# A recurrent sublayer re-cut from two halves of 512 tokens into four groups of 256 tokens

**Profile.** How to read it: one execution, slowest core, us unless ns; L and a number is a source line. 1 busy time by engine, 2 the same in 40 slices (tenths; PEclk the granted TensorE clock), 3 DMA queues, 4 the chain that set the end, 5 groups by cost and what they waited for, 6 DMA issues and landing times. The chain is left out here.

```text
span 344.1 us, 6189 instructions
## 1 busy us (share of the span) xinstructions
PE 251.0 (73%) x2106; PEld 143.7 (42%) x2106; DVE 239.2 (70%) x470; ACT 195.2 (57%) x295; POOL 84.1 (24%) x118
## 2 busy tenths in 40 slices
PE   0593395899476785328188989798979889878995
PEld 0442353545253372305023444344434434335994
DVE  5699955396971488890386787787778788745664
ACT  2495468545468954116100675675667787786453
POOL 7939600002200000300724132232223440010000
PEclk9999589899658869555655698999899999999999
DMA  7920000018050000000011111111101011000011
GB/s 238 400 73 1 0 2 1 0 67 301 0 170 0 2 1 15 0 0 0 24 48 40 36 30 57 26 55 27 54 24 54 24 43 41 2 0 2 17 46 63
DMA packets 14895, 17.06 MB, mean 50 GB/s; under 512 B 2568, under 2 KB 12824, under 8 KB 14872
## 3 DMA queue, kind: packets, MB, share of 16 engines
q1 hardware_dynamic: 14872, 16.75, 15.2%
HBM read 10.30 MB, written 1.05 MB: 33 GB/s over the span
## 5 line engine op out<-in xcount | busy, mean ns | idle before, releaser
L1140 DVE TENSOR_REDUCE mx<-ps 128x2 f16<-128x512 f32 x128 | 82.0, 686 | 22.8 <-PE ps L1528 22.3
L763 ACT ACTIVATE xc<-ps 128x1024 f32<-128x1024 f32 x64 | 63.7, 1026 | 26.1 <-PE ps L1542 26.0
L1528 PE MATMUL ps<-xpp 32*128 32x256 f16 x256 | 38.5, 299 | 12.2 <-DVE mx L1140 7.3
L1555 PE MATMUL ps<-xc,dtt 128*32 128x256 f32 x512 | 37.7, 406 | 0.1
L1528 PEld LDWEIGHTS ps<-xpp 32*128 32x128 f16 x256 | 11.7, 96 | 40.9 <-DVE mx L1140 22.4
L1451 PE MATMUL ps<-xmw,attqk 128*64 128x256 f32 x64 | 20.8, 455 | 8.5 <-DVE taps L1052 5.6
L1328 PE MATMUL ps<-W,xq 128*128 128x512 bf16 x96 | 24.6, 406 | 1.0 <-ACT xq L577 1.0
L1542 PE MATMUL ps<-xpp 32*128 32x256 f16 x256 | 24.3, 282 | 0.2 <-ACT xc L763 0.2
L1052 DVE TENSOR_TENSOR taps<-ps,ropet 128x512 f32<-128x512 f32 x16 | 11.0, 687 | 18.4 <-POOL taps L461 10.3
L471 POOL TENSOR_TENSOR xpp<-taps,xpp 128x256 f16<-128x256 f32 x16 | 10.7, 671 | 45.7 <-ACT xpp L738 45.7
L1413 PE MATMUL ps<-xpp,taps 128*128 128x512 f32 x48 | 21.3, 594 | 0.4 <-DVE xpp L930 0.4
(11 more groups left out here) (165 smaller groups left out, 542.6 us busy)
## 6 DMA issues: line engine op xcount, KB each, us to landing
xpp<-xpp SPq DMA_DIRECT2D x96, 32.0 KB, 1.9
W<-w_x SPq DMA_DIRECT2D x1, 2048.0 KB, 12.6
W<-w_gate SPq DMA_DIRECT2D x1, 2048.0 KB, 8.8
X<-x_in SPq DMA_DIRECT2D x2, 512.0 KB, 4.6
W<-w_dt SPq DMA_DIRECT2D x1, 1024.0 KB, 8.0
W<-w_lin SPq DMA_DIRECT2D x1, 1024.0 KB, 11.3
X<-ctx_in SPq DMA_DIRECT2D x1, 1024.0 KB, 5.5
taps<-X SPq DMA_DIRECT2D x8, 128.0 KB, 2.0
```

Of the source, the lines that this page charges most:

```text
L763: act.activation(pt[2 * (u % 2) + q], ps[:, 2 + 2 * q:4 + 2 * q, :], ACT.Exp).then_inc(e_ok, 1)
L1140: dve.tensor_reduce(mx[b][:, hg, :, 2 * pair + e], ps[:, e, :].rearrange("p (q k) -> p q k", q=2), AX, ALU.max, negate=True).then_inc(s_re ...
L1528: last = pe.matmul(ps[:, e, q * D:(q + 1) * D], qst[slot][head, b, hg, q * P:(q + 1) * P], kst[slot][head, b, hg, :], start=True, stop=True)
L1555: last = pe.matmul(ps[32 * g:32 * g + 32, 6, hg * D:(hg + 1) * D], vst[slot][:, b, k, GRP * hg + g, :], pt[2 * (u % 2) + g // 2][:, g % 2, ...
```

**Starting point.**

- time, median of 3 runs: 343.5 us (343.45 to 349.65)
- the profiled execution's own time: 345.97 us
- span of the profiled execution: 344.1 us
- TensorE / VectorE / ScalarE / GpSimd busy: 251.0 / 239.2 / 195.2 / 84.1 us
- TensorE's mean granted clock: 0.856 of full

**Task.**

```python
h = rmsnorm(x, norm_w)
xp = bitlinear(h, input_proj_w)                       # 256 -> 512 channels
xc = depthwise_conv1d(xp, conv_w, conv_b, d_conv // 2)[:, :T]
A = -softplus(A_log)
dt = clip(softplus(bitlinear(xc, dt_proj_w)), 0.001, 1.0)
bc = bitlinear(xc, x_proj_w)
b_t, c_t = clip(bc[..., :inner], -5, 5), clip(bc[..., inner:], -5, 5)
alpha = exp(clip(dt * A, -10, 0))
prefix = cumprod(alpha, axis=1)                       # along the 64 tokens of a sequence
g = dt * b_t / prefix_shift                           # prefix, one token earlier
y = silu(nan_to_num(prefix * cumsum(g, axis=1) * tanh(c_t)))
out = residual + bitlinear(y, out_proj_w)
```

**Change tried.** The half becomes a group of 256 tokens, two tiles, and there are four. The dt and b products of a group use PSUM banks 4 and 5, the channel-row transposes, the c product and the transposed scan result banks 6 and 7, so that groups at different stages hold different banks; the tiles for decay, scan input, prefix and scan result have a copy for each of two groups. Each engine's program is rewritten so that steps of three groups alternate. ScalarE's copies of dt and b are gone: VectorE clips straight from PSUM, in units of the integer product, with limits divided by the scales (`lim`, worked out for each group beside the largest magnitude), and the scales go into the exponential and into the product of b and dt. The scan steps keep their size, now 256 tokens by 2 x 128 channels. For the second half of the tokens two of four channel tiles of the convolution move from TensorE to VectorE, as they were already in the first half. The ScalarE table is switched twice more. The `high` steps of the first q and k tile move ahead of the last group's tanh and rounding. The rounding of the last two weights on GpSimd is cut into pieces of 512 columns. The diff is cut: of the lines taken out only the two copies are shown, since the old functions and programs stand in the listing above.

```diff
+NG = 4
+GT = NT // NG
+GN = TOK // NG
+GB = GN // T
...
-            def read_dt(h, i):
-                act.wait_ge(dt_full, CT * h + i + 1)
-                if h:
-                    act.wait_ge(u_ok, CT * h)
-                act.activation(dtt[:, i], ps[:, 4 + i, :], ACT.Copy, scale=sxw[:, h, 0, i:i + 1]).then_inc(dt_read, 1)
...
-            def read_b(h, i):
-                act.wait_ge(b_full, CT * h + i + 1)
-                act.activation(bb[:, i], ps[:, 4 + i, :], ACT.Copy, scale=sxw[:, h, 1, i:i + 1]).then_inc(b_read, 1)
...
+            def quantise_x(g):
+                for i in range(GT):
+                    rounded_x(g, i)
+                for i in range(GT):
+                    act.wait_ge(xb_full, GT * g + i + 1)
+                    integers(g, i, 4 + i, xq_ok)
+
+            def exp_dt(g, i):
+                h, t = g // 2, GT * (g % 2) + i
+                act.wait_ge(dcl_ok, GT * g + i + 1)
+                d = dtt[:, GT * (g % 2) + i]
+                act.activation(d, d, ACT.Exp, scale=sxw[:, h, 0, t:t + 1]).then_inc(exp_ok, 1)
+
+            def ln_dt(g, i):
+                act.wait_ge(exp_ok, GT * g + i + 1)
+                d = dtt[:, GT * (g % 2) + i]
+                act.activation(d, d, ACT.Ln, bias=ones[:, 0:1]).then_inc(dt_ok, 1)
+
+            def softplus(g):
+                exp_dt(g, 0)
+                exp_dt(g, 1)
+                ln_dt(g, 0)
+                ln_dt(g, 1)
...
+            def decay(g, ct):
+                act.wait_ge(dtT_full, 2 * g + ct // 2 + 1)
+                if g > 1:
+                    act.wait_ge(hm_ok, 2 * (g - 1))
+                act.activation(al[:, g % 2, ct, :, 1:TS],
+                               ps[:, 6 + ct // 2, (ct % 2) * GN:(ct % 2 + 1) * GN].rearrange("p (b t) -> p b t", t=T),
+                               ACT.Exp, scale=negA[:, ct:ct + 1]).then_inc(dec_ok, 1)
+
+            def scan_input(g, c):
+                act.wait_ge(uT_full, 2 * g + c + 1)
+                if g > 1:
+                    act.wait_ge(hm_ok, 2 * (g - 1))
+                act.activation(uu[:, g % 2, 2 * c:2 * c + 2].rearrange("p c b t -> p (c b) t")[:, :, 1:TS],
+                               ps[:, 6 + c, :].rearrange("p (b t) -> p b t", t=T), ACT.Copy).then_inc(uu_ok, 1)
+
+            def scan_inputs(g):
+                for ct in range(CT):
+                    decay(g, ct)
+                for c in range(2):
+                    scan_input(g, c)
...
+            act.preload_act_table_set("natural_log_exp_and_others")
+            act.wait_ge(consts, 2)
+            act.wait_ge(in_small, 48)
+            link(act.activation(alog[:, 0, :], chn[:, :, CA], ACT.Abs))
+            link(act.activation(alog[:, 1, :], alog[:, 0, :], ACT.Exp, scale=-1.0))
+            act.activation(alog[:, 2, :], alog[:, 1, :], ACT.Ln, bias=ones[:, 0:1]).then_inc(a_ok, 1)
+            absum(0)
+            round_w(0)
+            tokens(0)
+            absum(1)
+            first_taps(0)
+            absum(2)
+            round_w(1)
+            convolved(0, range(DVE_CT))
+            absum(3)
+            act.wait_ge(consts, 9)
+            quantise_x(0)
+            tokens(1)
+            softplus(0)
+            act.wait_ge(na_ok, 1)
+            scan_inputs(0)
+            first_taps(1)
+            quantise_x(1)
+            softplus(1)
+            act.preload_act_table(ACT.Exp)
+            convolved(1, (0,))
+            tanh_c(0)
+            convolved(1, (1,))
+            residual(0)
+            quantise_x(2)
+            tanh_y(0)
+            scan_inputs(1)
+            quantise_z(0)
+            act.preload_act_table_set("natural_log_exp_and_others")
+            softplus(2)
+            act.preload_act_table(ACT.Exp)
+            tanh_c(1)
+            residual(1)
+            quantise_x(3)
+            tanh_y(1)
+            scan_inputs(2)
+            quantise_z(1)
+            act.preload_act_table_set("natural_log_exp_and_others")
+            softplus(3)
+            act.preload_act_table(ACT.Exp)
+            tanh_c(2)
+            tanh_y(2)
+            scan_inputs(3)
+            tanh_c(3)
+            quantise_z(2)
+            high(1, 0, 0)
+            high(0, 0, 0)
+            tanh_y(3)
+            quantise_z(3)
...
+            def convolve(h):
...
                 for k in (1, 2, 3):
...
+            def limits():
+                dve.wait_ge(w_scale, 3)
+                for k, (w, value) in enumerate(((1, DT_HI), (1, DT_LO), (2, 5.0), (2, -5.0))):
+                    last = dve.tensor_scalar(lim1[:, k:k + 1], rws[:, w:w + 1], value, None, ALU.mult)
+                link(last)
...
+                    dve.tensor_scalar(sxw[:, h, k, ts], am[:, h, 1, ts], ws127[:, 1 + k:2 + k], None, ALU.mult)
+                link(dve.tensor_scalar(rc[:, 0, h, ts], rc[:, 0, h, ts], 127.0, None, ALU.mult))
+                dve.tensor_tensor(lim[:, h, :, ts], rc[:, 0, h, ts].rearrange("p (a i) -> p a i", a=1).to_broadcast(
+                    [P, 4, GT]), lim1[:].rearrange("p (k a) -> p k a", a=1).to_broadcast([P, 4, GT]),
+                                  ALU.mult).then_inc(mx_ok, 1)
+
+            def clip_dt(g, i):
+                h, t = g // 2, GT * (g % 2) + i
+                dve.wait_ge(dt_full, GT * g + i + 1)
+                if g > 1:
+                    dve.wait_ge(dtT_full, 2 * (g - 1))
+                dve.tensor_scalar(dtt[:, t], ps[:, 4 + i, :], lim[:, h, 0, t:t + 1], lim[:, h, 1, t:t + 1], ALU.min,
+                                  ALU.max).then_inc(dcl_ok, 1)
+
+            def clip_b(g, i):
+                h, t = g // 2, GT * (g % 2) + i
+                dve.wait_ge(b_full, GT * g + i + 1)
+                if g > 1:
+                    dve.wait_ge(uT_full, 2 * (g - 1))
+                dve.tensor_scalar(bb[:, t], ps[:, 4 + i, :], lim[:, h, 2, t:t + 1], lim[:, h, 3, t:t + 1], ALU.min,
+                                  ALU.max).then_inc(bcl_ok, 1)
+
+            def clips(g):
+                for i in range(GT):
+                    clip_dt(g, i)
+                for i in range(GT):
+                    clip_b(g, i)
+
+            def scan_inputs(g):
+                h = g // 2
+                for i in range(GT):
+                    t = GT * (g % 2) + i
+                    dve.wait_ge(bcl_ok, GT * g + i + 1)
+                    dve.wait_ge(dt_ok, GT * g + i + 1)
+                    dve.scalar_tensor_tensor(bb[:, t], bb[:, t], sxw[:, h, 1, t:t + 1], dtt[:, t], ALU.mult,
+                                             ALU.mult).then_inc(u_ok, 1)
+
...
+            clip_dt(0, 0)
+            clip_dt(0, 1)
             ternary(2)
+            clip_b(0, 0)
+            clip_b(0, 1)
+            scaled_input(1)
+            scan_inputs(0)
+            largest_x(1)
+            dve.wait_ge(consts, 9)
+            scans(0)
+            clips(1)
+            convolve(1)
             dve.wait_ge(xq_tok, HALVES)
             dve.wait_ge(in_att, 64)
             for qk in range(2):
                 dve.wait_ge(bias_ok, 2 * qk + 1)
                 dve.scalar_tensor_tensor(bct[:, qk], ropet[:, 1], attb[:, 2 * qk + 1:2 * qk + 2], xmw[:, qk],
                                          ALU.mult, ALU.add).then_inc(bias_ok, 1)
+            gates(0)
             ternary(3)
+            largest_x(2)
+            scan_inputs(1)
             largest_z(0)
+            clips(2)
+            scans(1)
+            largest_x(3)
+            scan_inputs(2)
+            gates(1)
+            largest_z(1)
+            clips(3)
+            add_output(0)
             dve.wait_ge(xo_read, CT * HALVES + 1)
             stats(0)
+            scans(2)
             dve.wait_ge(n_st, 1)
             moments(0)
+            scan_inputs(3)
+            gates(2)
             normalise(0)
+            dve.wait_ge(xo_read, CT * HALVES + 2)
+            stats(1)
+            largest_z(2)
+            dve.wait_ge(n_st, 2)
+            moments(1)
+            add_output(1)
             cossin(1, 0)
+            scans(3)
             cossin(0, 0)
             normalise(1)
+            dve.wait_ge(xo_read, CT * HALVES + 3)
             stats(2)
             dve.wait_ge(n_st, 3)
+            gates(3)
             moments(2)
+            add_output(2)
             cossin(1, 1)
+            largest_z(3)
             cossin(0, 1)
             normalise(2)
+            add_output(3)
...
             tokens_x(0)
             weight_sum(3)
             pe.wait_ge(w_tern, 2)
+            project_dt(0)
+            pe.wait_ge(w_scale, 4)
+            transpose_tokens(1)
             pe.wait_ge(w_tern, 3)
+            project_b(0)
+            project_in(1)
+            tokens_x(1)
             channels_dt(0)
             channels_u(0)
+            convolve(1, (0,))
+            project_dt(1)
+            convolve(1, (1,))
+            project_b(1)
+            project_c(0)
             tokens_h(0)
+            tokens_x(2)
+            project_dt(2)
             channels_dt(1)
             channels_u(1)
```

(259 more changed lines are left out.)

315 lines of the change are left out of this document (45 added, 270 removed).

**Forecast.** The prediction took no engine as full and each half as bound by its own chain. From 343.5 us it took 10 for the recurrent stretch and 8 for the passage to attention: 325.5, said as 326, 316 to 340 in 8 of 10.

**Outcome.** The kernel now needs 6.6% less time.

| | before | after |
|---|---|---|
| time, median | 343.48 us | 319.93 us |
| lowest to highest | 340.26 to 349.65 us | 319.37 to 320.41 us |
| span of the profiled execution | 344.1 us | 318.0 us |
| TensorE / VectorE / ScalarE busy | 251.0 / 239.2 / 195.2 us | 233.2 / 251.3 / 189.4 us |
| TensorE's mean granted clock | 0.856 | 0.900 |

The ratio of the times is 0.934, with a 95% interval of 0.928 to 0.941. Executions more than 1.5% above the fastest of their kernel, such as the 349.65 us above, count as slow, and every ratio here compares the others with those of the kernel before that ran beside them.

The account below looks back on a forecast made before the run.

Parts of the forecast that it names:

- No engine was full, and overlap would raise VectorE's share: Recurrent stretch, 30 to 155 us: three groups in flight fill gaps, VectorE 88% busy, about 115 us instead of 125.
- VectorE's added work: Recurrent stretch: clips, convolution steps and small operations add about 12 us to VectorE, giving about 102 us of work.
- The six convolution steps: Recurrent stretch: six convolution steps add some 4 us of work on VectorE.
- The small operations for each group: Recurrent stretch: small operations for four groups instead of two, limits included, add 4 to 5 us on VectorE.
- The passage to the scores: Passage to attention: earlier `high` copies and two tiles instead of four at the end save about 8 us.
- The clip straight from PSUM: Recurrent stretch, VectorE: 16 clips from PSUM instead of SBUF cost about 4 us more.
- The rival: Alternating order: engines wait in turn, VectorE stays at 72% with 12 us more work, 352 us; slower given 0.08.

**Why the prediction was right, and which terms were mis-sized.**

The change took the kernel from 343.5 to 319.9 us, a ratio of 0.934 (0.928 to 0.941); the forecast was 326 us, 316 to 340. The profiled execution became 26.1 us shorter, and two causes make up most of that. The passage from the last scale of the recurrent sublayer to the first maxima of the scores lost 13.3 us, because ScalarE makes the two `high` copies earlier and because two tiles instead of four are left at its end. The recurrent stretch ahead of it lost 10.2 us, because the steps of several groups fill VectorE's waits and because VectorE no longer waits for ScalarE's copies.

What the alternation is worth in the stretch shows when the groups go through one after another, with the instructions and tiles of the changed kernel and two more table loads. The time was then 344.8 us in a single run, 24.9 more, and all of it came in the recurrent stretch: 139.6 us instead of 114.5, with VectorE's work nearly unchanged (105.4 against 104.0 us) and its idle time at 34.2 us instead of 10.5. The old kernel, in which the steps of a half's four tiles alternated, took 124.7 us there. So without the alternation the smaller groups lose more than they bring, even with the two convolution tiles moved to VectorE and GpSimd's weight rounding cut into pieces, which that run also had. What these two are worth was not measured by itself. The executions of one kernel lie up to 10 us apart here, so that 24.9 us stand clear of that in a single run too.

**No engine was full, and overlap would raise VectorE's share: right.** The forecast took VectorE from 72% busy to 88% and the stretch from 125 to 115 us. The trace shows 104.0 us of work in 114.5 us, 91%. That the length came out as forecast is in part luck: 2 us more work than the forecast had and a share 3 points higher cancel, each worth 2 to 4 us. The account closes: up to the last scale the idle time fell from 35.2 us (124.7 less 89.5 of work) to 10.5, the work rose by 14.5, and the stretch became 10.2 us shorter. Up to 3 us of these may be the spread between executions, as the old kernel with the two `high` copies moved took 121.8 us for the same stretch. The Trainium skill, "Perfetto Trace Analysis", section "Optimization Strategy", advises to find the gaps on the engine one optimises for and what each of them waits for, and to make those dependencies start sooner or complete faster. This trace agrees: the waits of VectorE with a named cause fell from 32.9 to 8.1 us.

**VectorE's added work was put at about 12 us and measured 14.5.** The clip out of PSUM was priced from a reduction over a PSUM tile, 0.62 us; it measured 0.80 to 0.81 us, against 0.43 from SBUF, so 16 of them cost 6 us more (16 times 0.38) and not 4. The Trainium skill, "VectorE: DVE Perf Modes", section "The perf-mode tier table" and its part "Why PSUM operands drop a tier", has this drop: an fp32 operation with one tensor runs at up to twice the base rate out of SBUF and at the base rate out of PSUM. The two durations, 0.43 and 0.81 us, agree with it. The six convolution steps took 4.1 us, as forecast. The small operations for each group, put at 4 to 5 us more, came out even (8.0 us in sum before, 8.2 after): two of them had been stretched in the old kernel beside GpSimd's weight rounding, as shown at the end. The other 4 us are spread over the remaining operations.

**The passage to the scores was put at 8 us less and measured 13.3: this is the term that was mis-sized.** The sum took the earlier `high` copies and the shorter last group as one gain of 8. The copies alone are worth about that. Moved early in the old kernel, they cut the passage from 18.2 to 10.4 us and took the kernel to 0.979 of its time (0.968 to 0.991); put back late in the changed one, they took the passage from 4.9 to 13.5 us and the kernel to 328.05 us, 8.1 more. The two tiles instead of four to round, turn and project come on top: 18.2 to 13.5 us with the copies late, 10.4 to 4.9 us with them early. The two gains add up, 7.8 and 5.5 us of the 13.3. With the copies late they stand behind the rounding in ScalarE's program, so that the two are one chain, and a saving in either part shortens it.

**The clip straight from PSUM was booked as a cost of 4 us; it is a net gain of 3 to 6 us.** The forecast named a wait of 1.3 us for ScalarE's copies but put no price on their removal; the old kernel has 16 such waits, 15.2 us in sum. With the copies put back and the overlap kept, VectorE had 7 to 8 us less work in the stretch, and yet the stretch took 119.2 us, or 117.9 with the copies of dt at another place in ScalarE's program, against 114.5 without them. The kernel took 326.2 and 325.7 us against 319.9: ratios to the kernel before of 0.951 (0.942 to 0.960) and 0.944 (0.938 to 0.951) against 0.934 (0.928 to 0.941), which makes 5.7 and 3.4 us. In both, VectorE's idle time doubled, to 23.0 and 21.2 us from 10.5, at the clip of b and at the tanh that ScalarE reaches later. Both placements have the loss; a third one was not tried. Whether it is the hand-over itself or the 10 us more that ScalarE then works in the stretch (75.3 against 65.5 us) was not separated.

**The rival, that the alternating order makes engines wait in turn and the time rises to 352 us, did not occur.** VectorE's longest wait in the stretch is 2.8 us, for one tanh.

From the first maxima to the end the profiled execution is 2.5 us shorter than before (168.6 against 171.1 us), which nothing in the forecast covers. The profiled execution of before took 345.97 us where the median is 343.5, and the old kernel with the two copies moved took 168.65 us for this part, so this is no gain that could be claimed.

**What to carry to other kernels.**

When the busiest engine of a phase works only 70% of it, look at what ends its waits. Two or more groups at different stages, with PSUM banks of their own, together with a clip straight from PSUM took its idle time from 35 to 10 us here, though the change gave that engine 14 us more to do; with the groups in sequence the idle time stayed at 34 us, and with the overlap but ScalarE's copies kept it stayed at 21 to 23. Cutting the work smaller does not do this by itself: in sequence the small groups were slower in that stretch than the larger halves. A hand-over to a less busy engine is not free because that engine has room; doing the work on the busiest one, at nearly twice the duration, was 3 to 6 us faster here. At the end of a phase, size each part of the chain up to the next phase by itself: here an early copy and a shorter last group added up, 7.8 and 5.5 us, where the forecast had one gain of 8.

**What the runs showed of the hardware.**

In the kernel after, a VectorE operation on SBUF that takes 0.34 us took 3.31 us while GpSimd ran memsets (start, duration):

```profile
69.28 0.34 DVE L1108 TENSOR_SCALAR xmw<-ropet,attb 128x256 f32<-128x256 f32 x1
70.06 3.31 DVE L1108 TENSOR_SCALAR xmw<-ropet,attb 128x256 f32<-128x256 f32 x1
...
70.48 3.76 POOL L465 MEMSET xpp<- 128x1024 f16 x4
```

The kernel before has the same loss at another operation (3.82 us for a clip that takes 0.42 us elsewhere, beside 3.62 us of the same memsets), so it does not bear on the difference. Its GpSimd passes over a whole weight had the same effect on two short VectorE operations, which take 0.17 and 0.36 us elsewhere. Cut into pieces of 512 columns, some 0.7 us each, the passes hardly disturb them (the kernel before, then after):

```profile
30.46 3.69 POOL L437 TENSOR_SCALAR W<-W,rws 128x4096 f32<-128x4096 f32 x1
32.45 1.73 DVE L951 TENSOR_SCALAR am<-am 128x4 f32<-128x4 f32 x1
34.23 3.61 POOL L439 TENSOR_SCALAR W<-W 128x4096 bf16<-128x4096 f32 x1
34.42 3.57 DVE L954 TENSOR_SCALAR sxw<-am,ws 128x4 f32<-128x4 f32 x2
...
32.11 0.17 DVE L949 TENSOR_SCALAR am<-am 128x2 f32<-128x2 f32 x1
32.52 0.43 DVE L952 TENSOR_SCALAR sxw<-am,ws 128x2 f32<-128x2 f32 x2
32.75 0.70 POOL L446 TENSOR_SCALAR W<-W,rws 128x512 f32<-128x512 f32 x1
```

Other operations pay for it in part: four VectorE passes over the tokens that took 1.14 us took 2.70 us beside the pieces. What the finer pieces are worth in time was not measured by itself. The Trainium skill, "SBUF — State Buffer", section "Who interferes with whom", says that a VectorE operation of one input at its two-port rate and a GpSimd instruction take one pair of ports in turn, the later one waiting whole. The rows on the memsets fit it, with 3.31 us for 0.34; a run without the memsets was not made.

A limit or scale read per partition, in place of a constant, also seems to cost time: the product of b and dt took 0.685 us before, and 0.746 us with the scale folded in, where the same kind of operation with a constant took 0.683 us; the clip out of PSUM with two such limits took 0.81 us where a reduction over the same tile takes 0.68 us. It was not measured by itself.
